# An audio tower on eight cores: the first top-two mixture's norm in two operations a chunk, its last expert after the loop, one wide beta product

## The chip, the cores and the metric

The kernel runs on the 8 cores of one Trainium2 chip. Each core computes one element of the batch from beginning to end and exchanges nothing with the others. The time is the device time of the slowest core, in microseconds (us).

## The reference, cut to what matters

The tower is a token convolution, then four pairs of an attention-like part and a feed-forward part, each added to a residual `h` after a LayerNorm without weights. Order of the stages: token convolution, phazor attention, expert-choice mixture, selective scan, **first top-two mixture** (L1_ffn), full attention, wave feed-forward, window attention, **second top-two mixture** (L3_ffn). The first top-two mixture is

```python
logits = xf @ router_w                      # xf = layernorm(h), (367, 128) on a core; 8 experts
gate_vals, idx = top_k(logits, 2)
gates = softmax(gate_vals)
for e in range(8):
    h = relu(xf @ w1[e] + b1[e]) @ w2[e] + b2[e]          # 128 -> 512 -> 128
    y = (z - mean(z)) * rsqrt(var(z) + 1e-6) * gamma[e] + beta[e]     # z = xf + h
    w = sum(where(idx == e, gates, 0))
    out = out + w[:, None] * y
```

The second one has the same two products and gates per expert, but no norm: `out = out + w[:, None] * (relu(xs @ w1 + b1) @ w2 + b2)`. Everything is float32.

## The kernel before, in words

**Layout.** `g.hidden` is the residual with the 128 features on the partitions and the 367 frames along the free dimension. Inside a mixture the result is kept the other way round: 128 frames on the partitions in three chunks (`CHUNKS` = 3, `PADDED` = 384 frames), each 128 features wide.

**Order of the work.** A stage is a block with one program for each engine, written out by hand; engines meet only at semaphores, and a stage begins on all engines once each has ended the stage before. Nothing is planned by a scheduler. `top_two(nc, g, name, with_norm)` is called twice, with the norm (`moe1`) and, three stages later, without it (`moe3`).

**TensorE (PE) in `top_two`.** After the LayerNorm's products it makes `up(0)`, the router's logits and (with the norm) the rows of `x` turned, then for each expert `e`: `up(e+1)` (L1294: four products of 367 columns) and `down(e)` (L1304: twelve products of 128 columns, four for each chunk). `down(e)` waits for `weighed` to reach `e-1`, so that the accumulator of expert `e-2` is done with the PSUM bank. The seven first experts share two banks by turns; the last expert's three chunks lie in banks 0 to 2. At the end, for each chunk, a product of 8 rows adds beta weighed by the gates (L1334, `w.added`; in `moe3` that is `b2`), and a product with the identity turns `acc` back and adds to the same columns of bank 6 (L1336). With the norm, `keep_clock(nc, g, AT_END)` then issues four idle products (L347, into a spare bank). Every LayerNorm issues `IN_NORM` = 2 such products after each of its three steps.

**VectorE (DVE) in `top_two` with the norm, for each of the first seven experts:** one addition of the PSUM result to `base` (L1432, 384 columns; `base` = x rows + b2), `bn_stats` on three chunks (L1436), `bn_aggr` on three (L1440), then a wait for ScalarE's square root (L1353); `reciprocal` (L1445), times the gate (L1446, both 3 columns), three `tensor_scalar` that take the mean off and multiply by the gated inverse (L1448, one for each chunk), one product with gamma over 384 columns (L1452), one addition to `acc` over 384 columns (L1456). `find_last_stats` (L1416 to L1423: addition, `bn_stats`, `bn_aggr` of the last expert, by chunk) is called in the midst of expert 6, before it waits for its square root. After the loop the last expert's own inverse, three `tensor_scalar` (L1473), gamma (L1476) and three additions to `acc` by chunk (L1478) follow; each of these releases one product L1336. Last, `hidden` gets the result (L1485).

**GpSimd (POOL)** prepares `base` for the experts, two buffers by turns (L1283, both operands in SBUF): for expert `e` it waits for `base_used` to reach `e-1`, and DVE raises `base_used` after its `tensor_scalar` of expert `e-2`. **ScalarE (ACT)** reads the up products with relu and bias (L1347) and makes the square roots (L1353).

**After the stage** full attention begins with a LayerNorm: L365 (centring product), L387, L370, L389, L399, L377, and L402 on DVE, which makes its input. `L385` is the first ACT operation of each LayerNorm.

Of the kernel before, what the change touches and what calls it, by code (L numbers as in the profile page):

```python
# [15 lines left out]
ALU = mybir.AluOpType  # L16
# [3 lines left out]
CORES, IN_LEN, IN_CH, TAPS, DIM = 8, 375, 64, 9, 128  # L20
# [319 lines left out]
IN_NORM, AT_END = 2, 4  # L340


def keep_clock(nc, g, products):


    for _ in range(products):
        nc.tensor.matmul(g.ps[:, SPARE_BANK, 0:DIM], g.ident[:, :], g.centre[:, :], start=True, stop=True)  # L347
# [896 lines left out]
def top_two(nc, g, name, with_norm):  # L1244

    experts, inner = 8, 4
    w = g.moe[name]
    with ExitStack() as ctx:
# [38 lines left out]
        def _(pe):  # L1287
# [43 lines left out]
            pe.wait_ge(gates_copied, 1)  # L1331
            for c in range(CHUNKS):
                out = g.ps[:, OUT_BANK, c * DIM:(c + 1) * DIM]
                nc.tensor.matmul(out, w.added[:, :], gates_t[:, c * DIM:(c + 1) * DIM], start=True, stop=False)  # L1334
                pe.wait_ge(weighed, experts + c)
                ins = nc.tensor.matmul(out, acc[:, c, :], g.ident[:, :], start=False, stop=True)  # L1336
            ins.then_inc(turned, 1)
            if with_norm:
                keep_clock(nc, g, AT_END)
# [34 lines left out]
        def _(dve):  # L1374
# [35 lines left out]

            def find_last_stats():
# [14 lines left out]
            for e in range(last):  # L1426
# [3 lines left out]
                if with_norm:  # L1430
# [11 lines left out]
                    if e == last - 1:  # L1442
                        find_last_stats()
                    dve.wait_ge(std_ready, e + 1)
                    done(nc.vector.reciprocal(std[:, :], std[:, :]))  # L1445
                    done(nc.vector.tensor_tensor(std[:, :], std[:, :], gates[:, :, e], ALU.mult))  # L1446
                    for c in range(CHUNKS):
                        ins = nc.vector.tensor_scalar(y[:, c, :], src[:, c, :], mv[:, c, 0:1], std[:, c:c + 1],  # L1448
                                                      ALU.subtract, ALU.mult)
                    ins.then_inc(base_used, 1)  # L1450
                    dve.wait_ge(base_used, e + 1)
                    ins = nc.vector.tensor_tensor((y if e else acc)[:, :, :], y[:, :, :],  # L1452
                                                  w.gamma[:, e, :].unsqueeze(1).broadcast_to(wide), ALU.mult)
                    if e:
                        done(ins)
                        ins = nc.vector.tensor_tensor(acc[:, :, :], acc[:, :, :], y[:, :, :], ALU.add)  # L1456
# [11 lines left out]
            if with_norm:  # L1468
                dve.wait_ge(std_ready, experts)
                done(nc.vector.reciprocal(last_std[:, :], last_std[:, :]))  # L1470
                done(nc.vector.tensor_tensor(last_std[:, :], last_std[:, :], gates[:, :, last], ALU.mult))
                for c in range(CHUNKS):
                    ins = nc.vector.tensor_scalar(y[:, c, :], base[last % 2][:, c, :], last_mv[:, c, 0:1], last_std[:, c:c + 1],  # L1473
                                                  ALU.subtract, ALU.mult)
                done(ins)
                done(nc.vector.tensor_tensor(y[:, :, :], y[:, :, :], w.gamma[:, last, :].unsqueeze(1).broadcast_to(wide), ALU.mult))  # L1476
                for c in range(CHUNKS):
                    nc.vector.tensor_tensor(acc[:, c, :], acc[:, c, :], y[:, c, :], ALU.add).then_inc(weighed, 1)  # L1478
            else:
                for c in range(CHUNKS):  # L1480
                    dve.wait_ge(down_ready, experts + c)
                    nc.vector.scalar_tensor_tensor(acc[:, c, :], last_out(c), gates[:, c, last:experts], acc[:, c, :], ALU.mult,
                                                   ALU.add).then_inc(weighed, 1)
# [719 lines left out]
```

## Time and profile before

| | |
|---|---|
| median of 2 runs | 700.85 us (700.01 to 701.68) |
| the profiled execution, own time | 700.02 us |
| its span on the slowest core (core 0) | 698.2 us |
| spans of the cores 0 to 7 | 698.2, 697.5, 696.4, 696.7, 696.8, 697.0, 696.4, 693.3 us |
| mean granted TensorE clock of the cores | 0.848 to 0.875 |
| busy shares of core 0: PE, DVE, ACT, POOL | 75%, 76%, 44%, 34% |

The span runs from a core's first to its last instruction; the 1.8 us between it and the execution's own time lie around it. The granted clock of TensorE has two levels here, 1.0 (2.4 GHz) and 0.5 (1.2 GHz). A matmul of float32 appears as two records, so "x24" is twelve products. Idle time before an instruction stands in square brackets with what ended it.

### The profile page before, as it was taken

Reading aid. Unit: us, or ns where it says so; the run is one execution under the profiler, and the core shown is the slowest. Engines: PE = TensorE matmul, PEld = TensorE weight load, DVE = VectorE, ACT = ScalarE, POOL = GpSimd, SP = SyncE. Lnnn points to the kernel's source line nnn. Section 1 sums busy time; section 2 is a strip of 40 time slices with the busy share of each in tenths; the row PEclk is TensorE's granted clock in tenths of the full one; section 3 lists DMA queues with packets and bytes.
Section 4 is the critical chain, followed back from the end, with each engine's and each line's share of the span. In section 5 each row is a group of like instructions: output and inputs, shape, how many; then the busy total and the mean of one; then the engine's idle time right before and its main releaser. Section 6 shows DMA issues by size and latency. Waiting matters only on the chain. (4 is left out here: it accounts for less than half of the span.)

```text
span 698.2 us, 7479 instructions; the slowest of 8 cores (693.3 to 698.2 us)
## 1 busy us (share of the span) xinstructions
PE 523.7 (75%) x2298; PEld 287.5 (41%) x2298; DVE 530.3 (76%) x977; ACT 306.9 (44%) x678; POOL 238.5 (34%) x261
## 2 busy tenths in 40 slices
PE   6867667776778777897277778997898366667997
PEld 3523223232333332554033335786644211126776
DVE  7679999999999998474999996578252799943311
ACT  4354644433640000435456552542114498865441
POOL 5796692685655420200366660121200000000000
PEclk9868999999895858999589999999669755559999
DMA  5300000000000000560000000000420000000000
GB/s 125 117 7 0 0 0 1 0 1 1 0 1 0 0 0 1 140 246 1 0 1 0 0 1 1 2 0 1 131 112 1 0 1 0 1 0 1 1 1 11
DMA packets 8122, 15.90 MB, mean 23 GB/s; under 512 B 3889, under 2 KB 6674, under 8 KB 7314
## 3 DMA queue, kind: packets, MB, share of 16 engines
q1 hardware_dynamic: 8082, 15.42, 6.9%
q8 instruction: 18, 0.29, 0.2%
q14 instruction: 22, 0.18, 0.1%
HBM read 15.23 MB, written 0.19 MB: 22 GB/s over the span
## 5 line engine op out<-in xcount | busy, mean ns | idle before, releaser
L520 PE MATMUL ps<-phz_state,ident 128*128 128x368 f32 x256 | 116.9, 588 | 18.4 <-DVE phz_z L787 17.0
L704 POOL TENSOR_TENSOR phz_state<-phz_u,phz_drive 128x736 f32<-128x736 f32 x64 | 101.3, 1616 | 43.4 <-DVE phz_u L771 41.7
L807 DVE TENSOR_TENSOR_SCAN ps<-ps,phz_state 128x384 f32<-128x384 f32 x128 | 115.4, 948 | 0.1
L520 PEld LDWEIGHTS ps<-phz_state,ident 128*128 128x128 f32 x256 | 52.5, 226 | 60.6 <-issue 33.4
L1795 PE MATMUL ps<-wave_wav,wave_pick 128*32 128x367 f32 x256 | 42.8, 819 | 33.8 <-ACT wave_wav L1818 33.8
L1144 POOL TENSOR_TENSOR ssm_h<-ssm_u,ssm_b_lane 128x734 f32<-128x734 f32 x32 | 51.7, 1618 | 31.5 <-DVE ssm_hc L1210 19.9
L778 DVE TENSOR_TENSOR phz_state<-ps,phz_turn 128x736 f32<-128x736 f32 x64 | 59.2, 925 | 2.2
L511 PE MATMUL ps<-phz_v_parts,phz_to_lanes 96*128 96x367 bf16 x64 | 22.6, 366 | 49.8 <-DVE phz_u L771 49.8
L1218 DVE TENSOR_TENSOR_SCAN ssm_h<-ps,ssm_h 128x734 f32<-128x734 f32 x32 | 53.9, 1686 | 1.6 <-POOL ssm_h L1144 1.1
L1304 PEld LDWEIGHTS ps<-moe_w,moe_hid 128*128 128x128 f32 x384 | 45.2, 192 | 3.8 <-issue 0.5
L1077 PE MATMUL ps<-ssm_hc,ident 128*128 128x367 f32 x128 | 46.7, 489 | 0.0
L1304 PE MATMUL ps<-moe_w,moe_hid 128*128 128x128 f32 x384 | 45.4, 275 | 0.3 <-DVE moe_acc L1456 0.3
L1907 POOL MEMSET win_mask<- 128x256 f32 x1 | 0.3, 312 | 126.5 <-issue 126.5
L1294 PE MATMUL ps<-normed,moe_w 128*128 128x367 f32 x128 | 42.6, 476 | 0.5 <-DVE normed L402 0.5
L130 ACT ACTIVATE phz_prod<-phz_turn 128x32 f32<-128x32 f32 (+1 forms) x192 | 41.5, 306 | 2.3 <-POOL phz_turn L124 2.2
L1347 ACT ACTIVATE moe_hid<-ps,moe_b 128x367 f32<-128x367 f32 x64 | 33.6, 563 | 19.2 <-PE ps L1294 18.2
L771 DVE SCALAR_TENSOR_TENSOR phz_u<-ps,phz_vb,phz_k_rep 128x367 f32<-128x367 f32 x64 | 37.3, 592 | 4.2 <-PE ps L511 4.2
L511 PEld LDWEIGHTS ps<-phz_v_parts,phz_to_lanes 96*128 96x128 bf16 x64 | 6.1, 100 | 82.0 <-DVE phz_u L771 70.4
L1812 ACT ACTIVATE wave_wav<-wave_idx,wave_minus_pi 128x2208 f32<-128x2208 int32 x16 | 34.2, 2134 | 6.1 <-DVE wave_idx L1872 6.1
L1795 PEld LDWEIGHTS ps<-wave_wav,wave_pick 128*32 128x32 f32 x256 | 9.6, 158 | 65.9 <-ACT wave_wav L1818 42.5
L787 DVE TENSOR_TENSOR phz_z<-ps,phz_q_rep 128x368 f32<-128x368 f32 x64 | 34.1, 533 | 3.3 <-PE ps L520 3.3
L1058 PE MATMUL ps<-ssm_bc_parts,ssm_pick_bf 96*128 96x367 bf16 x32 | 10.6, 332 | 30.8 <-DVE ssm_hc L1210 22.5
(427 smaller groups left out, 980.8 us busy)
## 6 DMA issues: line engine op xcount, KB each, us to landing
moe_w<-in_moe_w SPq DMA_DIRECT2D x4, 2048.0 KB
moe_w<-in_moe_w SPq DMA_DIRECT2D x2, 1024.0 KB, 6.7
phz_wk<-in_wk_w SPq DMA_DIRECT2D x1, 512.0 KB
phz_wq<-in_wq_w SPq DMA_DIRECT2D x1, 512.0 KB
moe_gamma<-in_moe_gamma SPq DMA_DIRECT2D x1, 512.0 KB
moe_b<-in_moe_b SPq DMA_DIRECT2D x1, 512.0 KB
tok_w<-in_tok_kernel SPq DMA_DIRECT2D x1, 256.0 KB, 3.4
ssm_w_in<-in_ssm_w_in SPq DMA_DIRECT2D x1, 256.0 KB, 2.7
```

What stands on the lines that cost most here:

```text
L130: ins = self.nc.scalar.activation(self.products(c, m)[:, :, tile, :], self.turn[:, :, tile, 0:m], ACT.Copy, scale=self.turn[:, c, tile, n ...
L520: ins = nc.tensor.matmul(g.ps[:, Z_BANK, 0:TILES * SPAN].rearrange("p (a c) -> p a c", c=SPAN), g.ident[:, :], state[h % 2][:, part, c, :, ...
L704: ins = nc.gpsimd.tensor_tensor(state[h % 2][:, :, c, :, TERMS:], u[h % 2][:, :, c * SPAN:(c + 1) * SPAN].unsqueeze(1).broadcast_to(shape) ...
L771: stt(u[h % 2][:, t, 0:FRAMES], g.ps[:, v_bank(n), 0:FRAMES], g.vbias[:, n:n + 1], k_rep[h % 2][:, :], ALU.add, ALU.mult).then_inc(u_done, 1)
L778: tt(state[h % 2][:, :, c, :, TERMS:], scanned_state()[:, :, :, TERMS:], g.turn_tab[pair % TABLES][:, :, side * TILES:(side + 1) * TILES, ...
L807: nc.vector.tensor_tensor_scan(g.ps[:, STATE_BANK + part, 0:SCANNED], decays(h), mine, 0.0, ALU.mult, ALU.add).then_inc(scanned, 1)
L1077: ins = nc.tensor.matmul(g.ps[:, Y_BANKS[k], 0:FRAMES], g.ident[:, :], hc[st % RING][:, k, :], start=(st == 0), stop=(st == states - 1))
L1144: nc.gpsimd.tensor_tensor(h[st % 4][:, :, :], u[:, :, :], b_lane[st % RING][:, :].unsqueeze(1).broadcast_to([DIM, parts, FRAMES]), ALU.mul ...
L1218: nc.vector.tensor_tensor_scan(flat, d_a[st % sides], flat, 0.0, ALU.mult, ALU.add).then_inc(scanned, 1)
L1294: nc.tensor.matmul(g.ps[:, k, 0:FRAMES], w.w1[:, e, k * DIM:(k + 1) * DIM], x[:, 0:FRAMES], start=True, stop=True).then_inc(up_ready, 1)
L1304: ins = nc.tensor.matmul(out, hid[e % 2][:, k, c * DIM:(c + 1) * DIM], w.w2[:, e, k, :], start=(k == 0), stop=(k == inner - 1))
L1795: ins = nc.tensor.matmul(g.ps[group * rows:(group + 1) * rows, SUM_BANK, 0:FRAMES], g.wave_pick[:, part, n * rows:(n + 1) * rows], wav[b % ...
```

## The change

In the norm branch of `top_two`, on DVE:

- A new function `leave_mean` replaces the first half of an expert's norm: three `scalar_tensor_tensor`, (src - mean) * gamma, one for each chunk, issued directly after `bn_aggr`, before the wait for the square root. It raises `base_used`.
- The gated inverse is applied in the second operation: three `scalar_tensor_tensor`, y * std + acc, one for each chunk (for expert 0 a `tensor_scalar` into `acc`). The wide products with gamma and the wide additions are gone.
- `find_last_stats` moves from the midst of expert 6 to after the loop; the last expert then does the same two operations, and each chunk's second one raises `weighed`.

On PE, the three 8-row products with `w.added` become one of 384 columns ahead of all accumulations, in both mixtures. With the norm, 12 idle products (`IN_TAIL`) follow it, and the idle products at the end become `IN_NORM` (2) where they were `AT_END` (4).

```diff
--- before.py
+++ after.py
@@ -337,7 +337,7 @@
 
 
 SPARE_BANK = 3
-IN_NORM, AT_END = 2, 4
+IN_NORM, AT_END, IN_TAIL = 2, 4, 12
 
 
 def keep_clock(nc, g, products):
@@ -1329,14 +1329,16 @@
                                                start=True, stop=True)
                     ins.then_inc(gates_turned, 1)
             pe.wait_ge(gates_copied, 1)
+            nc.tensor.matmul(g.ps[:, OUT_BANK, 0:PADDED], w.added[:, :], gates_t[:, :], start=True, stop=False)
+            if with_norm:
+                keep_clock(nc, g, IN_TAIL)
             for c in range(CHUNKS):
-                out = g.ps[:, OUT_BANK, c * DIM:(c + 1) * DIM]
-                nc.tensor.matmul(out, w.added[:, :], gates_t[:, c * DIM:(c + 1) * DIM], start=True, stop=False)
                 pe.wait_ge(weighed, experts + c)
-                ins = nc.tensor.matmul(out, acc[:, c, :], g.ident[:, :], start=False, stop=True)
+                ins = nc.tensor.matmul(g.ps[:, OUT_BANK, c * DIM:(c + 1) * DIM], acc[:, c, :], g.ident[:, :], start=False,
+                                       stop=(c == CHUNKS - 1))
             ins.then_inc(turned, 1)
             if with_norm:
-                keep_clock(nc, g, AT_END)
+                keep_clock(nc, g, IN_NORM)
 
         @block.scalar
         def _(act):
@@ -1408,6 +1410,14 @@
             def last_out(c):
                 return g.ps[:, c, 0:DIM]
 
+            def leave_mean(src, mean, e):
+
+                dve.wait_ge(var_ready, e + 1)
+                for c in range(CHUNKS):
+                    ins = nc.vector.scalar_tensor_tensor(y[:, c, :], src[:, c, :], mean[:, c, 0:1], w.gamma[:, e, :],
+                                                         ALU.subtract, ALU.mult)
+                ins.then_inc(base_used, 1)
+
             def find_last_stats():
 
                 dve.wait_ge(base_ready, experts)
@@ -1439,21 +1449,17 @@
                     for c in range(CHUNKS):
                         ins = nc.vector.bn_aggr(mv[:, c, :], stats[:, c, :])
                     ins.then_inc(var_ready, 1)
-                    if e == last - 1:
-                        find_last_stats()
+                    leave_mean(src, mv, e)
                     dve.wait_ge(std_ready, e + 1)
                     done(nc.vector.reciprocal(std[:, :], std[:, :]))
                     done(nc.vector.tensor_tensor(std[:, :], std[:, :], gates[:, :, e], ALU.mult))
+                    dve.wait_ge(base_used, e + 1)
                     for c in range(CHUNKS):
-                        ins = nc.vector.tensor_scalar(y[:, c, :], src[:, c, :], mv[:, c, 0:1], std[:, c:c + 1],
-                                                      ALU.subtract, ALU.mult)
-                    ins.then_inc(base_used, 1)
-                    dve.wait_ge(base_used, e + 1)
-                    ins = nc.vector.tensor_tensor((y if e else acc)[:, :, :], y[:, :, :],
-                                                  w.gamma[:, e, :].unsqueeze(1).broadcast_to(wide), ALU.mult)
-                    if e:
-                        done(ins)
-                        ins = nc.vector.tensor_tensor(acc[:, :, :], acc[:, :, :], y[:, :, :], ALU.add)
+                        if e:
+                            ins = nc.vector.scalar_tensor_tensor(acc[:, c, :], y[:, c, :], std[:, c:c + 1], acc[:, c, :],
+                                                                 ALU.mult, ALU.add)
+                        else:
+                            ins = nc.vector.tensor_scalar(acc[:, c, :], y[:, c, :], std[:, c:c + 1], None, ALU.mult)
                 else:
                     for c in range(CHUNKS):
                         weight = gates[:, c, e:e + 1]
@@ -1466,16 +1472,15 @@
 
             dve.wait_ge(weighed, last)
             if with_norm:
+                find_last_stats()
+                leave_mean(base[last % 2], last_mv, last)
                 dve.wait_ge(std_ready, experts)
                 done(nc.vector.reciprocal(last_std[:, :], last_std[:, :]))
                 done(nc.vector.tensor_tensor(last_std[:, :], last_std[:, :], gates[:, :, last], ALU.mult))
+                dve.wait_ge(base_used, experts)
                 for c in range(CHUNKS):
-                    ins = nc.vector.tensor_scalar(y[:, c, :], base[last % 2][:, c, :], last_mv[:, c, 0:1], last_std[:, c:c + 1],
-                                                  ALU.subtract, ALU.mult)
-                done(ins)
-                done(nc.vector.tensor_tensor(y[:, :, :], y[:, :, :], w.gamma[:, last, :].unsqueeze(1).broadcast_to(wide), ALU.mult))
-                for c in range(CHUNKS):
-                    nc.vector.tensor_tensor(acc[:, c, :], acc[:, c, :], y[:, c, :], ALU.add).then_inc(weighed, 1)
+                    nc.vector.scalar_tensor_tensor(acc[:, c, :], y[:, c, :], last_std[:, c:c + 1], acc[:, c, :], ALU.mult, ALU.add
+                                                   ).then_inc(weighed, 1)
             else:
                 for c in range(CHUNKS):
                     dve.wait_ge(down_ready, experts + c)
```

## Rows read from the trace of the kernel before

**Rows 1.** Windows of core 0: length, busy of PE, PEld, DVE, ACT, POOL, PEclk, DMA
```profile
441.00:482.00 41.00, 40.71 (x250) 32.57 (x248) 30.78 (x103) 20.69 (x43) 10.18 (x8) 1.00 0.00 1
...
485.40:488.80 3.40, 0.00 (x0) 0.00 (x0) 3.12 (x14) 0.30 (x1) 0.00 (x0) 1.00 0.00 0
...
488.90:496.20 7.30, 5.39 (x18) 4.20 (x18) 2.50 (x8) 0.00 (x0) 0.00 (x0) 0.50 0.00 0
```

**Rows 2.** Timeline of core 0, experts 2 and 5 of the loop: start, length, engine, line
```profile
458.28 2.84 PE L1304 MATMUL ps<-moe_w,moe_hid 128*128 128x128 f32 x24
...
461.16 0.56 DVE L1432 TENSOR_TENSOR moe_base<-moe_base,ps 128x384 f32<-128x384 f32 x1 [0.98 <-PE ps L1304]
...
478.87 2.84 PE L1304 MATMUL ps<-moe_w,moe_hid 128*128 128x128 f32 x24
...
479.18 0.86 DVE L1448 TENSOR_SCALAR moe_y<-moe_base,moe_mv,moe_std 128x128 f32<-128x128 f32 x3
...
480.67 1.24 DVE L1456 TENSOR_TENSOR moe_acc<-moe_acc,moe_y 128x384 f32<-128x384 f32 x1
```

**Rows 3.** Timeline of core 0, the last two experts on VectorE
```profile
482.00 0.56 DVE L1432 TENSOR_TENSOR moe_base<-moe_base,ps 128x384 f32<-128x384 f32 x1
...
482.05 2.92 PE L1304 MATMUL ps<-moe_w,moe_hid 128*128 128x128 f32 x24 [0.34 <-DVE moe_acc L1456]
...
483.53 0.25 DVE L1416 TENSOR_TENSOR moe_base<-moe_base,ps 128x128 f32<-128x128 f32 x1
...
484.11 0.29 DVE L1416 TENSOR_TENSOR moe_base<-moe_base,ps 128x128 f32<-128x128 f32 x1
...
490.24 0.69 DVE L1478 TENSOR_TENSOR moe_acc<-moe_acc,moe_y 128x128 f32<-128x128 f32 x3
```

**Rows 4.** Timeline of core 0, end of the mixture and the next LayerNorm
```profile
490.59 0.79 PE L1336 MATMUL ps<-ident,moe_acc 128*128 128x128 f32 x2 [5.20 <-DVE moe_acc L1478]
...
494.06 1.91 PE L347 MATMUL ps<-centre,ident 128*128 128x128 f32 x8
...
494.31 0.54 DVE L1485 TENSOR_TENSOR hidden<-hidden,ps 128x367 f32<-128x367 f32 x1 [3.38 <-PE ps L1336]
...
496.27 1.56 PE L365 MATMUL ps<-hidden,centre 128*128 128x367 f32 x2 [0.30 <-PEq L1248]
...
502.22 0.54 DVE L402 TENSOR_TENSOR normed<-normed,ps 128x367 f32<-128x367 f32 x1 [1.87 <-PE ps L377]
```

**Rows 5.** Timeline of core 0, LayerNorm ahead of this mixture, clock 1.00
```profile
435.08 0.60 DVE L1239 SCALAR_TENSOR_TENSOR hidden<-normed,ssm_ln,hidden 128x367 f32<-128x367 f32 x1
...
436.23 0.86 PE L365 MATMUL ps<-hidden,centre 128*128 128x367 f32 x2 [0.41 <-PEq L1000]
...
440.01 0.54 DVE L402 TENSOR_TENSOR normed<-normed,ps 128x367 f32<-128x367 f32 x1 [1.03 <-PE ps L377]
```

**Rows 6.** Timeline of core 0: the new operation's form, beside POOL and alone
```profile
445.33 1.95 POOL L1283 TENSOR_TENSOR moe_base<-moe_x_rows,moe_b 128x384 f32<-128x384 f32 x2 [5.50 <-ACT moe_x_rows L1359]
...
445.37 1.00 DVE L1395 SCALAR_TENSOR_TENSOR moe_lg<-moe_first,moe_lg 128x24 f32<-128x24 f32 x1
...
689.00 0.87 DVE L1463 SCALAR_TENSOR_TENSOR moe_acc<-ps,moe_gates,moe_acc 128x128 f32<-128x128 f32 x3 [4.28 <-PE ps L1304]
```

**Rows 7.** Timeline of core 0, end of the second mixture
```profile
691.57 0.48 PE L1334 MATMUL ps<-moe_gates_t,moe_b 8*128 8x128 f32 x2
...
693.64 0.49 PE L1336 MATMUL ps<-ident,moe_acc 128*128 128x128 f32 x2
...
694.17 0.54 DVE L1485 TENSOR_TENSOR hidden<-hidden,ps 128x367 f32<-128x367 f32 x1 [2.14 <-PE ps L1336]
```

**Rows 8.** Timeline of core 1, its attention stage from the LayerNorm's end
```profile
497.27 0.54 DVE L402 TENSOR_TENSOR normed<-normed,ps 128x367 f32<-128x367 f32 x1 [1.03 <-PE ps L377]
...
541.05 0.20 ACT L385 ACTIVATE wave_ln_root_first<-eps 128x1 f32<-128x1 f32 x1
```

**Rows 9.** Timeline of core 0, where its attention stage ends
```profile
544.34 0.20 ACT L385 ACTIVATE wave_ln_root_first<-eps 128x1 f32<-128x1 f32 x1
```

## The prediction

> **What bounds the kernel now.** I read the page's busy shares first: VectorE 76%, TensorE 75%, so no engine bounds the whole and the stage itself must be read. Its windows [rows 1] show, of 41 us in the loop over the experts, 40.71 in which TensorE is busy at clock 1.00; then 3.4 us in which TensorE does nothing and VectorE is busy for 3.12; then 7.3 us at clock 0.50. The loop fills TensorE, the end of the stage is VectorE's chain, and TensorE does what follows at half its clock.
>
> The timeline shows that VectorE, too, is full in the loop. `down` begins at 458.28 for expert 2 and at 478.87 for expert 6: (478.87 - 458.28)/4 = 5.15 us for an expert on TensorE. VectorE's additions L1432 stand (482.00 - 461.16)/4 = 5.21 us apart [rows 2, 3]. At expert 2 the addition came 2.88 us after `down` began; at expert 6 it comes 3.13 after, so VectorE has fallen 0.25 us behind. At 482.05 TensorE waits 0.34 us for VectorE, once [rows 3].
>
> **The loop after the change.** Addition, `bn_stats` and `bn_aggr` take 482.00 to 483.53, with the semaphore behind them 1.65 us [rows 3]. Then come three operations of `leave_mean`, the inverse and the gate (0.2 each, 3 columns), and three operations into `acc`. A `scalar_tensor_tensor` of 128 columns takes 0.87/3 = 0.29 us with one source in PSUM [rows 6]. No row has one of 128 columns with all sources in SBUF: one of 367 columns took 0.60 [rows 5], the upper end; a plain addition of 128 columns took 0.25 [rows 3], the lower. I take 0.29, the row nearest in form and width. Sum: 1.65 + 0.88 + 0.4 + 0.87 = 3.8 us. The wait for ScalarE's root costs nothing any more, since `leave_mean` covers it; without that cover it would be 0.3.
>
> Against this stands POOL. Its preparation of `base` now starts right behind `leave_mean`. VectorE operations that read two tensors in SBUF are held beside it: 24 columns took 1.00 us there, as long as one of POOL's own two took (1.95/2 = 0.98) [rows 6], and L1456 takes 1.24 in the loop [rows 2]. So one operation behind `leave_mean`, probably the gate, is held for 0 to 1.0 us. I take 0.85, which makes 4.65 us for an expert. That is below 5.15: VectorE no longer falls behind, and the addition of expert 6 comes at 478.87 + 2.88 = 481.75, 0.25 us earlier. TensorE's 0.34 us go too, but are worth nothing by themselves, since VectorE is later than the last product anyway.
>
> **The tail on VectorE.** From 481.75: 1.65 up to the statistics, 0.88, 0.42 for inverse and gate (POOL has nothing left to do here), 0.9 for `acc`: 485.6. Now comes `find_last_stats`, which stood inside expert 6 before. The last product ends 0.3 earlier than 484.97 [rows 3], so it waits for nothing; moving it leaves its price the same. A chunk takes 0.58 (483.53 to 484.11 [rows 3]) to 0.62, three 1.8, the aggregation 0.35: 487.75. `leave_mean` 0.88 (ScalarE's root beside it), inverse and gate 0.42: first operation into `acc` at 489.05, and TensorE turns that chunk at 489.4 (0.35 later, as 490.59 is later than 490.24 [rows 3, 4]). It was 490.59: 1.2 us gained. Two passes of 384 columns (gamma, `acc`) per expert have gone into operations that were there before.
>
> **TensorE behind it.** Before, six products, two a chunk, run from 490.59 at clock 0.50, the last 0.80 long, and `hidden` is added at 494.31, 3.72 us after the first [rows 4]; that makes 0.72 apart. After, beta is in the bank already and three products follow VectorE at 0.29; at full clock one takes 0.49 [rows 7]. 489.4 + 0.58 + 0.49: addition at 490.5. At half clock it would be about 0.7 later (0.48 apart, as eight records take 1.91, and 0.80 long [rows 4]).
>
> Which of the two, the 12 idle products decide. Twelve products of the same shape take 2.84 us at full clock [rows 2]; with the wide beta product (0.65 to 0.8) TensorE is busy from 484.6 to 488.2 and then idle for 1.2 us instead of 5.2 or so. The clock was still 1.00 through 3.4 idle us before it fell [rows 1]. I take full clock: 494.31 - 490.5 = 3.8 us gained, 1.2 of it VectorE's.
>
> **The border of the stage.** The idle products at half clock end at 494.06 + 1.91 = 495.97, and the next stage's first product starts 0.30 later; VectorE had ended at 494.85 [rows 4]. So the idle products set the border. After, two of them at full clock take about 0.5 and end before VectorE's addition, which then sets it: 490.5 + 0.54 + 0.55 (435.08 + 0.60 to 436.23 [rows 5]) = 491.6, where it was 496.27. That is 4.6 us in all.
>
> **The next stage.** Its LayerNorm took 502.22 - 496.27 = 5.95 us at clock 0.50 [rows 4]; the same steps took 440.01 - 436.23 = 3.78 at 1.00 [rows 5]. So up to 2.2 us more. But the rest of attention takes 544.34 - 502.22 = 42.1 us on core 0 [rows 4, 9] and 541.05 - 497.27 = 43.8 on core 1 [rows 8], where the clock came back sooner and fell sooner: 1.7 us of it may be given back. Bounds 2.2 and 0.5; I take 0.8, nearer to core 1, whose clock was high at the LayerNorm's end as it will be now.
>
> **The second mixture.** Six products from 691.57 to 694.13, 0.41 apart [rows 7], become a wide one and three: 0.65 and 0.18 (0.41 less 0.24, what a change between 8 and 128 rows adds), two steps of 0.24, and 0.49: 693.4. VectorE's chunks are ready before. Gain 0.75, at least 0.4 if the wide product takes 1.0 us, at most 0.9.
>
> **The sum.** 4.6 + 0.8 + 0.75 = 6.15 us. The profiled execution took 700.02 (its span 698.2 and 1.8 around it) and lies 0.83 below the median of the runs. So 693.9 for it, and 700.85 - 6.15 = 694.7 us as a median.
>
> The Trainium skill (VectorE: DVE Perf Modes, section "The perf-mode tier table") says that a float32 `tensor_scalar` in SBUF runs at twice the rate of an operation that reads two tensors, and that speaks against this change, which replaces the one by the other. The trace doesn't bear it out at this width: three of L1448 take 0.86 us [rows 2], three of L1463 0.87 [rows 6]. If 64 of 128 cycles (0.07 us, an estimate from that page) were lost on each of the 12 new operations of the tail, the sum would be 5.3 and the time 695.5.
>
> **The rivals.** (1) *The clock falls all the same.* Only five products stand between two idle stretches, 1.2 us ahead of them and 1.0 us at the border. For it: the next LayerNorm follows thinly, too, and the fall on core 0 came behind a single idle stretch, at 488.9 [rows 1]. Against: each new stretch is a third of that. The gain at the border is then 3.9 to 4.6, that of the next stage nothing: 695.5 to 696.2. (2) *VectorE becomes the bound of the loop*, and the kernel slower than before. An expert has six new operations; if one costs 0.29 + d, the expert takes 4.65 + 6d. Above 5.15, from d = 0.083, this costs 6d - 0.5 on each of six experts and 11d in the tail, 47d - 3.0 together. It eats the gain from d = 0.19, 0.48 us an operation. At the upper end of 0.60 [rows 5] it costs 11.6: 706.3. For it: three tensors in SBUF, and a hold by POOL on this very form [rows 6]. Against: POOL works once an expert, and can hold one operation for 1 us. (3) *It is given back later.* Where the clock falls in attention and in the windows stage depends on when they begin; all of the LayerNorm's gain and 2 us more may go: 697.5. (4) *The idle products are in the way*, so that they don't do what they are said to. At half clock they would end 5.8 us after 485.4, at 491.2, and the turn would wait for them: about 697. Against: the clock is 1.00 there. (5) *`tensor_scalar` was really the quicker operation*: the rows give the two the same 0.29 us [rows 2, 6]; if the new one took a quarter more, 0.07, the twelve of the tail would take 0.8 us more, 695.5.
>
> **How the numbers follow.** The forecast gets 0.55, the rivals 0.22, 0.03, 0.13, 0.02 and 0.05. The low end has 2.2 in the next stage and 0.9 in the second mixture, 7.7 us in all, and 0.8 for the scatter of the runs: 692.4. The high end takes in rivals 1, 4 and 5 and most of 3: 698.2. About 2% (14 us) is what a measurement of this kernel tells from no change, and no case of weight goes so far: faster 0.01, within 0.98, slower 0.01.
>
> **What would show it.** Right: clock 1.00 from the loop to the end of the next LayerNorm; three L1336 within 1.1 us, the first at about 489.4; `hidden` added near 490.5; L365 near 491.6 and the LayerNorm's last step 3.8 us later; the six new operations 0.29 us each and one small one near 1 us beside POOL; additions 5.15 us apart. Wrong: additions over 5.2 us apart, clock 0.50 near 491, an attention stage as long as before.

## The result and the profile after

| | before | after |
|---|---|---|
| median of the runs | 700.34 us (698.81 to 704.2, 10 runs) | 693.56 us (691.09 to 722.12, 11 runs) |
| ratio, 95% interval | | 0.9896 (0.9871 to 0.992) |
| the profiled execution, own time | 700.02 us | 696.10 us |
| spans of the cores | 693.3 to 698.2 us | 686.4 to 694.3 us |

The ratio is 7.3 us off 700.85; the two medians lie 6.8 us apart. In a few executions the cores of one die show a lower granted clock and the time is longer (722.12 is one): medians and ranges here include them, ratios leave them out, and stretches read from traces leave out such cores.

The two traces were cut at the first ACT operation of each LayerNorm (L385), on every core. Means over eight cores, in us:

| stretch | before | after |
|---|---|---|
| mixture, to the addition of expert 6 | 45.78 | 45.55 |
| to the first of the last expert's operations into `acc` | 54.03 | 52.53 |
| from there to the addition to `hidden` | 4.07 | 1.46 |
| from that addition to L365 | 1.96 | 1.08 |
| whole mixture | 60.04 | 55.04 |
| attention stage (LayerNorm in it: 5.41, then 3.78) | 47.87 | 46.36 |
| wave stage | 85.81 | 85.81 |
| window stage | 15.65 | 15.46 |
| second mixture, to the addition to `hidden` | 49.23 | 48.43 |

Of these means over the cores 5.0 + 1.5 + 0.2 + 0.8 = 7.5 us are gained, where the ratio says 7.3.

Timeline of core 0 after, expert 6 and the end of the mixture, as in [rows 2 to 4] (start, length, engine, line):

```profile
476.74 0.56 DVE L1442 TENSOR_TENSOR moe_base<-moe_base,ps 128x384 f32<-128x384 f32 x1 [0.61 <-PE ps L1304]
...
481.89 0.55 DVE L1442 TENSOR_TENSOR moe_base<-moe_base,ps 128x384 f32<-128x384 f32 x1 [0.60 <-PE ps L1304]
...
484.54 0.16 DVE L1455 TENSOR_TENSOR moe_std<-moe_std,moe_gates 128x3 f32<-128x3 f32 x1
...
485.30 2.94 PE L347 MATMUL ps<-centre,ident 128*128 128x128 f32 x24
485.65 0.29 DVE L1426 TENSOR_TENSOR moe_base<-moe_base,ps 128x128 f32<-128x128 f32 x1
...
487.32 0.32 DVE L1433 BATCH_NORM_AGGREGATE moe_last_mv<-moe_stats 128x2 f32<-128x6 f32 x3
...
487.68 0.88 DVE L1417 SCALAR_TENSOR_TENSOR moe_y<-moe_base,moe_last_mv,moe_gamma 128x128 f32<-128x128 f32 x3
488.47 0.17 DVE L1478 RECIPROCAL moe_last_std<-moe_last_std 128x3 f32<-128x3 f32 x1
...
488.87 0.88 DVE L1482 SCALAR_TENSOR_TENSOR moe_acc<-moe_y,moe_last_std,moe_acc 128x128 f32<-128x128 f32 x3
...
489.28 1.01 PE L1337 MATMUL ps<-ident,moe_acc 128*128 128x128 f32 x6 [1.04 <-DVE moe_acc L1482]
490.13 0.61 PE L347 MATMUL ps<-centre,ident 128*128 128x128 f32 x4
490.33 0.54 DVE L1490 TENSOR_TENSOR hidden<-hidden,ps 128x367 f32<-128x367 f32 x1 [0.58 <-PE ps L1337]
...
491.41 0.85 PE L365 MATMUL ps<-hidden,centre 128*128 128x367 f32 x2 [0.67 <-PEq L1248]
...
495.19 0.54 DVE L402 TENSOR_TENSOR normed<-normed,ps 128x367 f32<-128x367 f32 x1 [1.03 <-PE ps L377]
```

Additions stand 5.15 us apart, and VectorE now waits 0.60 for TensorE ahead of each: the loop is TensorE's alone. The three turned products follow VectorE by 0.41, all within 1.01 us. The idle time of TensorE ahead of them is 1.04 us, where it was 5.20 [rows 4], and the idle products at the border (490.13 to 490.74) end before VectorE's addition does at 490.87.

The groups of lines of core 0 after, 436 to 478 (busy us, mean ns):

```profile
L1283 POOL TENSOR_TENSOR moe_base<-moe_x_rows,moe_b 128x384 f32<-128x384 f32 x7 | 6.9, 999 | 28.3 <-DVE moe_y L1417 22.8 <-ACT moe_x_rows L1361 5.5
L1455 DVE TENSOR_TENSOR moe_std<-moe_std,moe_gates 128x3 f32<-128x3 f32 x5 | 4.9, 978 | 0.2
L1417 DVE SCALAR_TENSOR_TENSOR moe_y<-moe_base,moe_mv,moe_gamma 128x128 f32<-128x128 f32 x15 | 4.4, 348 | 0.2
...
L1459 DVE SCALAR_TENSOR_TENSOR moe_acc<-moe_y,moe_std,moe_acc 128x128 f32<-128x128 f32 x12 | 3.5, 348 | 0.1
```

The gate product L1455, three columns wide, takes 978 ns in the loop, as long as POOL's operation beside it (999), and 0.16 in expert 6, when POOL has nothing left to do.

Windows of core 0 after, as in [rows 1] (length, busy of PE, PEld, DVE, ACT, POOL, then PEclk):

```profile
484.40:488.20 3.80, 3.80 (x28) 3.05 (x26) 3.52 (x17) 0.30 (x1) 0.00 (x0) 1.00 0.01 2
488.20:491.00 2.80, 1.50 (x11) 1.27 (x10) 2.02 (x8) 0.00 (x0) 0.00 (x0) 1.00 0.00 0
491.00:495.70 4.70, 4.06 (x26) 3.28 (x26) 1.41 (x5) 0.94 (x3) 1.86 (x4) 1.00 0.46 151
495.80:506.00 10.20, 9.61 (x48) 4.92 (x48) 6.12 (x10) 2.45 (x3) 3.02 (x1) 1.00 0.95 327
507.00:520.00 13.00, 12.35 (x56) 5.99 (x54) 5.47 (x7) 3.85 (x5) 0.00 (x0) 0.50 0.00 0
```

The clock is 1.00 through the turn and the LayerNorm, on all eight cores. Then, in attention, it falls: the last window, 13.00 us at 0.50, has TensorE busy for 12.35. It falls on every core, but not at the same place in the stage, and the attention stage still ends at different times. Its end on cores 0 and 4 (ScalarE's first operation of the next stage), from the same timeline:

```profile
538.98 0.20 ACT L385 ACTIVATE wave_ln_root_first<-eps 128x1 f32<-128x1 f32 x1
...
534.57 0.20 ACT L385 ACTIVATE wave_ln_root_first<-eps 128x1 f32<-128x1 f32 x1
```

Core 4's mixture ended at 488.50, so its attention took 46.1; core 0's ended at 491.38, 47.6. Six cores took 45.9 to 46.1, cores 0 and 1 took 47.6.

The end of the second mixture on core 0, as in [rows 7]:

```profile
688.81 0.91 PE L1332 MATMUL ps<-moe_gates_t,moe_b 8*128 8x384 f32 x2
...
689.65 0.94 PE L1337 MATMUL ps<-ident,moe_acc 128*128 128x128 f32 x6
690.62 0.54 DVE L1490 TENSOR_TENSOR hidden<-hidden,ps 128x367 f32<-128x367 f32 x1 [1.35 <-PE ps L1337]
```

### The profile page after: what moved, and what is told of

It reads as the page before. It is cut to its first block and busy times, and to the rows that moved or that the text cites. A ratio compares the mean times of both kernels' runs of the same rounds, so it can differ in the third digit from the quotient of the medians.

```text
span 694.3 us, 7517 instructions; the slowest of 8 cores (686.4 to 694.3 us)
## 1 busy us (share of the span) xinstructions
PE 512.4 (74%) x2310; PEld 282.9 (41%) x2310; DVE 529.5 (76%) x984; ACT 307.3 (44%) x678; POOL 236.5 (34%) x261
## 5 line engine op out<-in xcount | busy, mean ns | idle before, releaser
L520 PE MATMUL ps<-phz_state,ident 128*128 128x368 f32 x256 | 108.4, 551 | 22.1 <-DVE phz_z L787 21.1
L520 PEld LDWEIGHTS ps<-phz_state,ident 128*128 128x128 f32 x256 | 48.8, 211 | 60.6 <-issue 30.4
L608 ACT CAST phz_v_parts<-ps 32x367 bf16<-32x367 f32 x24 | 11.0, 456 | 54.8 <-PE ps L504 47.1
```

The costliest lines, as they stand in the source:

```text
L520: ins = nc.tensor.matmul(g.ps[:, Z_BANK, 0:TILES * SPAN].rearrange("p (a c) -> p a c", c=SPAN), g.ident[:, :], state[h % 2][:, part, c, :, ...
```

## The experiments

All edits are to the kernel after. "Stage" is the first mixture, 60.04 before and 55.04 after; "turn" is the stretch from the first of the last expert's operations into `acc` to the addition to `hidden`, 4.07 and 1.46.

### TensorE's part without the idle products

```diff
-IN_NORM, AT_END, IN_TAIL = 2, 4, 12
+IN_NORM, AT_END, IN_TAIL = 2, 4, 0
```

> The changed kernel without its 12 idle products. Theory (the idle products keep TensorE's clock, and the clock is about half of the gain): TensorE idles some 4 us before the turned chunks, the clock is at 0.50 for them on most cores. hidden is added 0.7 us later than in the changed kernel (first acc operation to L1490: 2.2 us where it is 1.46), the next L365 comes 1.8 us behind L1490 where it is 1.08, and the LayerNorm takes 5.9 us where it took 3.8, of which attention gives some 0.5 back. In all 2.4 to 3.5 us slower than the changed kernel, 0.993 to 0.995 of the kernel before. Rival (the gain is VectorE's shorter chain and the wide product, the clock is hidden or given back in attention): 0.990, and the sum of mixture, LayerNorm and attention is within 0.5 us of the changed kernel's.

Measured: 700.96 us, where the kernel before took 707.61 beside it (ratio 0.9858, 0.9777 to 0.9939). The ratio rests on two of the five executions and lies outside the 0.993 to 0.995 that was expected; its interval is too wide to find 1 or 2 us. The trace says more. Timeline of its core 0:

```profile
485.58 0.88 DVE L1482 SCALAR_TENSOR_TENSOR moe_acc<-moe_y,moe_last_std,moe_acc 128x128 f32<-128x128 f32 x3
...
485.99 1.65 PE L1337 MATMUL ps<-ident,moe_acc 128*128 128x128 f32 x6 [3.90 <-DVE moe_acc L1482]
...
487.43 1.06 PE L347 MATMUL ps<-centre,ident 128*128 128x128 f32 x4
487.68 0.54 DVE L1490 TENSOR_TENSOR hidden<-hidden,ps 128x367 f32<-128x367 f32 x1 [1.21 <-PE ps L1337]
...
488.79 1.56 PE L365 MATMUL ps<-hidden,centre 128*128 128x367 f32 x2 [0.30 <-PEq L1248]
```

With 3.90 us of idle time ahead of the turn the clock was 0.50 on six cores (turn 2.10, LayerNorm 5.95). On two it fell only during the turn, at 487.7 on core 2, and was back at 1.00 before the LayerNorm's end (1.9, then 4.3). So of the turn's gain of 2.61 us the wide beta product, made ahead of the wait and not behind it, has 1.97, and the twelve idle products have 0.64. This split holds for this order, the wide product first and the clock still at 0.50: at full clock the same product is worth 0.80 (the second mixture, below), and no run has the idle products without it. To the 0.64 come up to 2.17 us in the LayerNorm; the whole attention stage took 47.85 on the mean of the cores, 1.5 more than with the idle products (46.36). The border is 1.11 us even at half clock: two idle products, ending at 488.49, hardly delay L365.

### Each engine's part alone

First TensorE's part with the VectorE code of before, then VectorE's part with the TensorE code of before:

```diff
             def find_last_stats():
...
-                    leave_mean(src, mv, e)
+                    if e == last - 1:
+                        find_last_stats()
...
+                    ins = nc.vector.tensor_tensor((y if e else acc)[:, :, :], y[:, :, :],
+                                                  w.gamma[:, e, :].unsqueeze(1).broadcast_to(wide), ALU.mult)
```

> TensorE's part of the change alone (wide beta product, 12 idle products, 2 at the end), VectorE as in the kernel before. Theory: VectorE's chain sets the first turned chunk, which comes 1.5 us later than in the changed kernel; TensorE idles 2.3 us where it idles 1.04, so the clock holds on some cores only. hidden is added 54.0 + 1.5 = 55.5 us after the mixture's first ACT operation (before 58.1), LayerNorm 3.8 to 5.9 us: 0.991 to 0.995 of the kernel before. TensorE waits for VectorE at the last expert (0.34 us) as before. Rival (the clock is everything): 0.990. Rival (VectorE's shortening is everything): 0.998, the gain only in the second mixture.

```diff
-            nc.tensor.matmul(g.ps[:, OUT_BANK, 0:PADDED], w.added[:, :], gates_t[:, :], start=True, stop=False)
-            if with_norm:
-                keep_clock(nc, g, IN_TAIL)
...
+                nc.tensor.matmul(out, w.added[:, :], gates_t[:, c * DIM:(c + 1) * DIM], start=True, stop=False)
...
-                keep_clock(nc, g, IN_NORM)
+                keep_clock(nc, g, AT_END)
```

> VectorE's part alone; TensorE as in the kernel before in both mixtures (three narrow beta products, no idle ones before, 4 at the end). Theory: VectorE's chain is as short as in the changed kernel (first acc operation of the last expert 52.5 us after the mixture's first ACT operation, 54.0 before), but the six products run at clock 0.50, 3.7 us, then the border 1.96: L1490 at 56.7 us (58.1 before), nothing gained in LayerNorm and attention nor in the second mixture: 1.4 us, 0.998 of the kernel before. Rival (VectorE was the bound and its shortening brings most of the gain): 0.993 or less.

| | first into `acc` | turn | border | stage | run | ratio |
|---|---|---|---|---|---|---|
| before | 54.03 | 4.07 | 1.96 | 60.04 | | |
| TensorE's part alone | 54.02 | 1.32 | 1.06 | 56.38 | 702.16 | 0.9926 (0.9863 to 0.9989) |
| VectorE's part alone | 52.53 | 4.13 (two cores 3.86, 3.95) | 1.97 | 58.60 (58.33, 58.42) | 704.06 | 0.9958 (0.9899 to 1.0017) |
| both | 52.53 | 1.46 | 1.08 | 55.04 | | 0.9896 |

The two cores in brackets are those where the clock fell only during the turn, not ahead of it.

In the mixture the two are almost independent: 3.66 and 1.44 us, 5.10 together, 5.00 measured. In the next stage they aren't. Core 4 with TensorE's part alone (VectorE's tail is longer there, and so is TensorE's wait):

```profile
487.66 0.94 PE L1337 MATMUL ps<-ident,moe_acc 128*128 128x128 f32 x6 [1.91 <-DVE moe_acc L1480]
488.43 0.61 PE L347 MATMUL ps<-centre,ident 128*128 128x128 f32 x4
...
489.69 1.56 PE L365 MATMUL ps<-hidden,centre 128*128 128x367 f32 x2 [0.65 <-PEq L1248]
```

After 1.91 us of idle time the turn still ran at full clock, but the clock fell at 488.9, and the LayerNorm took 4.6 to 5.95 us on cores 4 to 7. On cores 0 to 3, whose clock stood at 0.81 until about 460 and which are left out of the table, it took 3.78 behind the same gap. With VectorE's shorter tail the gap is 1.04 us, and with 12 or more idle products the clock held into the LayerNorm on every core of every profiled execution with both parts.

### How many idle products

6, 16 and 24 where the change has 12:

```diff
-IN_NORM, AT_END, IN_TAIL = 2, 4, 12
+IN_NORM, AT_END, IN_TAIL = 2, 4, 6
```

> The changed kernel with 6 idle products where it has 12, so that TensorE idles 2.5 us ahead of the turned chunks where it idles 1.04. Theory: as in the run with TensorE's part alone (2.3 us of idle time), the turned chunks still run at full clock (1.46 us to L1490) and the clock falls on most cores in the LayerNorm: LayerNorm 3.8 to 5.9 us. Rival (six are as good as twelve): 3.8 us on all cores.

> The changed kernel with 16 idle products, which end at about the moment when the first turned chunk can start. Theory: nothing changes, 53.99 us to L1490 and clock 1.00 on all cores, since the clock held with 12 already. Rival (a queue of idle products delays the first turned chunk even if it ends in time): L1490 0.2 us later or more.

> The changed kernel with 24 idle products before the turned chunks where it has 12. Theory: they are queued ahead of the turned chunks, so they end at about 5.7 us behind their start and hold the turn back: the first L1337 comes 1.7 us later, L1490 1.6 us later (55.6 us after the mixture's first ACT operation), nothing else changes, the clock is 1.00. Rival (TensorE is not late, the price is hidden): L1490 at 54.0 us.

| idle products | turn | border | stage | LayerNorm |
|---|---|---|---|---|
| 0 | 2.10 on six cores, 1.9 on two | 1.11 | 55.7 and 55.5 | 5.95 on six, 4.3 on two |
| 6 | 1.46 on six, 2.1 on two | 1.08, 1.11 | 55.04, 55.7 | 3.78 on four, 5.9 on four |
| 12 | 1.46 | 1.08 | 55.04 | 3.78 |
| 16 | 1.46 | 1.08 | 55.04 | 3.78 |
| 24 | 2.76 | 1.08 | 56.34 | 3.78 |

One of the cores that lost the clock with 6 (core 2):

```profile
485.65 1.60 PE L347 MATMUL ps<-centre,ident 128*128 128x128 f32 x12
489.63 1.65 PE L1337 MATMUL ps<-ident,moe_acc 128*128 128x128 f32 x6 [2.38 <-DVE moe_acc L1482]
...
492.43 1.56 PE L365 MATMUL ps<-hidden,centre 128*128 128x367 f32 x2 [0.30 <-PEq L1248]
```

and core 0 with 24 (48 records), where the idle products are still running when VectorE's first chunk is ready:

```profile
482.44 5.62 PE L347 MATMUL ps<-centre,ident 128*128 128x128 f32 x48
...
486.02 0.88 DVE L1482 SCALAR_TENSOR_TENSOR moe_acc<-moe_y,moe_last_std,moe_acc 128x128 f32<-128x128 f32 x3
...
487.91 0.83 PE L1337 MATMUL ps<-ident,moe_acc 128*128 128x128 f32 x6
```

Six leave it to chance, twelve and sixteen keep the clock on every core at no cost, and 24 cost 1.30 us. Single runs: 699.55 with 6, 695.98 with 16, 692.21 with 24. The last lies lowest although its stage is the longest. Attention went well on its cores: from L402 on it took 37.8 us on two cores, 40.5 on three, 42.1 on three. With 16 it took 37.8 (two cores), 40.6, 42.1 to 42.3 (four) and 43.8. Core 3 with 16, windows of the attention stage:

```profile
495.80:506.00 10.20, 8.53 (x54) 4.45 (x53) 8.16 (x12) 0.96 (x1) 0.00 (x0) 1.00 0.80 264
506.00:520.00 14.00, 13.06 (x108) 5.99 (x106) 4.75 (x7) 7.95 (x11) 0.00 (x0) 1.00 0.00 1
```

Here the clock never fell, and the same instructions that took 43.8 us on core 0 after took 37.8. A single run of such a kernel says little about a change of 1 us.

### The border: four idle products again

```diff
-                keep_clock(nc, g, IN_NORM)
+                keep_clock(nc, g, AT_END)
```

> The changed kernel with four idle products at the mixture's end, as before, where it has two. Theory after the first runs (at full clock four products end 1.1 us after the last turned one, just past VectorE's addition): the next L365 comes 1.1 to 1.2 us behind L1490 where it is 1.08, so the 0.9 us gained at this border are had by either of the two, a full clock or two products less. Rival (the number of idle products sets the border, as my prediction put it): 1.5 us or more behind L1490.

Border 1.15 on all cores, stage 55.12; one run, 695.29 (701.55 before). At full clock four products cost 0.07 us, and two at half clock 0.03 (the first experiment). Only four at half clock made the border 1.96.

### The second mixture with its narrow products

```diff
+                if not with_norm:
+                    nc.tensor.matmul(g.ps[:, OUT_BANK, c * DIM:(c + 1) * DIM], w.added[:, :], gates_t[:, c * DIM:(c + 1) * DIM],
+                                     start=True, stop=False)
```

> The changed kernel with three narrow products of b2 in the second mixture, as before; the first mixture as changed. Theory: only the last stretch changes: six products 0.41 apart, L1490's counterpart 0.8 us later (49.2 us after that mixture's first ACT operation, 48.4 in the changed kernel), ratio 0.0011 above the changed kernel's 0.990. Rival (the wide product only moves a wait to VectorE's last chunk): no difference in that stretch.

That stretch takes 49.23 again on all cores (48.43 with the wide product), so 0.80 us are the wide product's. The run: 698.46, ratio 0.9887 (0.983 to 0.9944); the interval doesn't resolve it, the trace does.

### The last expert's statistics back inside expert 6

```diff
                     leave_mean(src, mv, e)
+                    if e == last - 1:
+                        find_last_stats()
```

> The changed kernel with the last expert's statistics back inside expert 6, right behind its leave_mean, ahead of its inverse. Theory: VectorE has the same work in another order and never waits, so the last expert's first acc operation stays within 0.1 us of 52.53 us after the mixture's first ACT operation. Rival (the move itself shortened the tail, since the last product's chunks came too late where the statistics stood): 0.3 us later or more, with a wait of VectorE for L1304 ahead of the second or third chunk.

The first operation into `acc` came at 52.38 on every core, 0.15 us earlier than with the move (within 0.1 was expected); stage 54.89. Runs: 692.18 and 699.85. Its core 0:

```profile
484.57 0.31 DVE L1433 BATCH_NORM_AGGREGATE moe_last_mv<-moe_stats 128x2 f32<-128x6 f32 x3
484.80 0.14 DVE L1456 RECIPROCAL moe_std<-moe_std 128x3 f32<-128x3 f32 x1
```

Behind the aggregation stands an operation that doesn't need its result and starts 0.23 us after it; in the kernel after, `leave_mean` needs it and starts 0.36 after (487.32 to 487.68). That would make most of the 0.15. The move is a small loss, not a part of the gain.

### Idle products inside attention

If the clock never fell there, attention would take 37.8 us behind L402 and not 42. First, one idle product behind each plain score unit from the third on:

```diff
+                    if u >= 2:
+                        keep_clock(nc, g, 1, PV_BANKS[1])
```

> The changed kernel with one idle product behind each of the ten plain score units 2 to 11 of full attention, in the bank that is free until the second group's maxima. In the narrow-second run one core kept clock 1.00 through attention and needed 37.8 us from the LayerNorm's end where cores that fell to 0.50 need 42 to 44. Theory (attention's thin products let the clock fall, and that costs 4 us, some of it what the LayerNorm had gained): clock 1.00 until the wave stage, 38 to 39 us for this stretch, 4 us less in all: 0.983 to 0.985 of the kernel before. Rival (the idle products only lengthen TensorE's chain, as attention is bound by maxima and exponentials): 42 us or more at any clock, ratio 0.990 or above.

Then idle products only where TensorE was seen to wait:

```diff
+                    keep_clock(nc, g, 2 if u <= group_units + 1 else 1 if u <= group_units + 3 else 0, free)
...
+                if u == 0:
+                    keep_clock(nc, g, 1, free)
```

> The changed kernel with the last expert's statistics inside expert 6 (0.15 us shorter, as measured) and idle products in attention only where TensorE waits for another engine: 2 ahead of the first scores, 1 behind them, 2 behind the value products, 2 behind each of the plain units 1 to 7, 4 behind the first turned maxima, 1 behind each of the first transposed unit and of the plain units 8 and 9. Theory (attention's length is set by where its own sparse stretch lets the clock fall; idle products cost nothing where TensorE waits, and 4 us where it is the bound, as 37.8 against 41.8 us at clock 1.00 in the last runs): clock 1.00 through attention on every core, 38 to 39.5 us from the LayerNorm's end to the wave stage where the changed kernel has 42.1 to 43.8; 3 to 4 us less in all, 0.984 to 0.986 of the kernel before. Rival (the clock falls in spite of it, and the idle products then run at half clock ahead of the scores): 44 us and more on some cores, as in the run before, and no gain.

Both missed. The first: 705.2 us (692.43 to 706.47). Its ratio, 0.9899 (0.9856 to 0.9943), is no better than the change's and rests on the two shortest of six executions (692.43 and 696.85); the other four took 705.15 to 706.47, and the profiled one of them shows where the time goes. Behind L402 three of its cores kept the clock and took 41.8 us, so that the idle products themselves cost 4.0; two took 43.2, and three 50.7 to 57.1, with the clock low for 20 to 34 us. The second: 710.78 (704.11 to 711.62), ratio 1.01 (1.0059 to 1.0141), longer than the kernel before. Three cores kept the clock and took 45.2, the others 56.1 or 63.7. The score products of the second one at full clock, core 0:

```profile
501.26 0.89 PE L1579 MATMUL ps<-att_k,att_q 32*128 32x367 f32 x4
502.08 0.71 PE L347 MATMUL ps<-centre,ident 128*128 128x128 f32 x4
502.72 0.89 PE L1579 MATMUL ps<-att_k,att_q 32*128 32x367 f32 x4
```

A unit takes 1.46 us here, 0.82 for the scores and 0.64 for two idle products. Without them seven of VectorE's maxima on core 0 after take 5.89 us (from 502.58), 0.84 each, against 0.82 for a unit's scores: the wait of TensorE at a unit was far shorter than the 0.64 put into it. And once the clock fell it stayed low for long; a window of core 4:

```profile
500.30:540.80 40.50, 39.85 (x140) 21.07 (x140) 11.27 (x13) 4.86 (x6) 0.00 (x0) 0.51 0.08 30
```

No version was found that beats the kernel after by more than the 0.15 us of the stage.

## Why the prediction was right, and where it was off

The time forecast was 694.7 us, the median measured 693.56, inside the range; the likeliest case came about. The mechanism was right; the gain was put too low, 6.15 us where the ratio gives 7.3, and nearly all of that lies in two terms. The profiled execution took 696.10 where 693.9 was forecast for it, for a reason that is given under "given back later". The steps:

- **The loop.** The addition of expert 6 came 0.23 us earlier (45.78 to 45.55), where 0.25 had been worked out. An expert takes VectorE 4.55 us (5.15 less 0.60), forecast 4.65; the held operation was indeed the gate product: 0.98 us where it takes 0.16 alone, a delay of 0.82 where 0.85 was taken. The Trainium skill (SBUF — State Buffer, section "Who interferes with whom") says that a VectorE instruction with two SBUF inputs contends with a GpSimd instruction that reads SBUF; the trace agrees, 978 ns beside POOL and 0.16 us without it.
- **The tail.** From that addition to the first operation into `acc`: forecast 7.30, measured 6.98. Each group of three operations was put down at its whole length, 0.88, while the next operation starts 0.79 behind its start (487.68 to 488.47), and the statistics' chunks follow each other at 0.51 to 0.53, where [rows 3] had shown 0.58. VectorE's gain up to that point was so 1.50 us, not 1.2.
- **The turn.** Forecast 1.45, measured 1.46 with the clock 1.00 on all cores: 2.6 us gained, of which the wide product has 2.0 and the idle ones 0.6, taken in that order. One reading of before was wrong, without harm to the sum: five products, not six, ran from 490.59 on. The first beta product had run at 484.90, ahead of the wait, and the 0.72 from one to the next is (493.48 - 490.59)/4. The border: forecast 1.1, measured 1.08. The idle products did set it before, but the prediction changed their number and the clock at once; either alone is enough, as four at half clock were needed for the 1.96.
- **That moving the statistics leaves the price the same** failed, by 0.15 us.
- **The second mixture.** Forecast 0.75, measured 0.80, the whole of it the wide product's. The turned ones began 0.84 behind its start, where 0.65 and 0.18 had been put.
- **The next stage is the term that was mis-sized.** The LayerNorm took 3.78 us as said, but of the bounds 2.2 and 0.5 the value taken, 0.8, was near the wrong end: the mean gain is 1.5 (47.87 to 46.36). I took it from core 1 before, whose clock was high at the LayerNorm's end too, and read the LayerNorm's 2.17 from core 0 alone; on the mean of the cores it gained 1.6 (5.41 to 3.78), and the rest of attention gave back 0.1 (42.44 to 42.55) where I had taken 1.4. Six cores took 45.9 to 46.1. Cores 0 and 1 took 43.8 behind L402, as core 1 had before.
- **Sum.** 5.0 + 1.5 + 0.8 = 7.3, and 0.2 in the window stage by chance of the clock, where 4.6 + 0.8 + 0.75 = 6.15 was forecast. Of the missing 0.4 of the mixture 0.3 are the tail, the missing 0.7 is attention.

The rivals:

- **The clock falls all the same:** not with twelve products, on no core. With six it did, on two of eight cores at the turn and on two more in the LayerNorm, and with VectorE's long tail in the LayerNorm. It was nearer than the full clock on eight cores makes it look. What I had set against it, the clock still at 1.00 through 3.4 idle us, was core 0's alone: before, the clock fell 2.5 (core 7) to 3.5 us (core 0) after TensorE had gone idle.
- **VectorE becomes the bound:** no. Three of the new operations take 0.88 us; each is 348 ns long and overlaps the next.
- **Given back later:** on core 0 alone. There the LayerNorm's 2.17 us are met by 1.67 more in the rest of attention, 0.72 more in the wave stage and 1.89 in the window stage. (On core 1 the same stretches took what they had taken before, and it kept its LayerNorm's 0.7.) In the profiled execution core 0 is the slowest (694.3, the others 686.4 to 691.1); it had also begun the mixture 1.9 us or more later than the others, at 436.34, and that execution lies 2.5 us above the median.
- **The idle products are in the way:** not 12, nor 16. With 24 they are, for 1.30 us.
- **`tensor_scalar` was the quicker one:** three of the new operation take 0.88 us, three of the old took 0.86 [rows 2]. The Trainium skill (VectorE: DVE Perf Modes, section "The perf-mode tier table") says that a float32 `tensor_scalar` in SBUF runs at twice the rate of an operation that reads two tensors. The loss that this would have made here did not come about, but the traces agree with the rate by the column. Core 0 after, min/median/max in ns:

```profile
L1462 DVE TENSOR_SCALAR moe_acc<-moe_y,moe_std x3: 279/279/286, 453.8 to 454.2; 128x128 f32<-128x128 f32 x3
...
L1160 DVE TENSOR_SCALAR ssm_uc<-ssm_u,ssm_conv_w,ssm_cols x2: 468/469/470, 322.7 to 325.0; 128x367 f32<-128x367 f32 x2
...
L1235 DVE TENSOR_SCALAR hidden<-hidden,ssm_ln x1: 402/402/402, 430.7 to 430.7; 128x367 f32<-128x367 f32 x1
```

With one scalar for each partition (L1462, L1235) `tensor_scalar` takes 279 ns at 128 columns and 402 at 367; with two it takes 342 (L1448 before) and 469; the new form takes 348 and 600 [rows 5]. From 128 to 367 columns the old form grows by 127 ns and the new one by 252, twice as much. So the old operation was the quicker one by its columns and lost that to its second scalar (63 to 67 ns). At 128 columns the exchange is even; at 367 it would cost 0.13 us an operation. Why the second scalar costs this isn't shown.

**What decides how long attention takes** can be ordered, though no run here could steer it. On every core the clock changes between 1.00 and 0.50 only at moments that lie whole multiples of one fixed step apart, and the kernel doesn't set where they lie. Take the 56 cores, in eight kernels, that ran the unchanged attention code and had clock 1.00 through the LayerNorm, and sort them by where L402 falls between two such moments. Their times behind L402 then form bands that follow each other without an exception: 42.1 us, 37.8, 40.5, 37.8, 40.7, 43.8, then 42.3 falling to 42.0. How much of the LayerNorm's gain attention keeps is therefore in part a matter of luck in its starting moment, and the value taken for it could not be sure from two cores of one trace. What stays open is why each place gives its band, and what lets the clock fall there at all.

## What to carry to other kernels

Where a wait for another engine ends a stage and TensorE has work on both sides of it, look at the granted clock behind the wait: a dozen idle products that end before the wait does cost nothing, and here they were worth 0.6 us at the turn and 1.5 in the next stage; products that don't need the awaited data, as the beta product, belong ahead of it (2.0 us at half clock, 0.8 at full). Count them so that a rest of idle time stays (here 12 or 16; 24 were in the way, 6 left it to chance), and shorten the other engine's chain as well, since the clock held on every core behind 1.04 us of idle time and not behind 1.91 or 2.38. Don't fill the many short waits of an engine that is nearly busy: the products cost more than the waits held. Before one operation takes another's place, compare the two at the width that is used: here they were even at 128 columns and wouldn't have been at 367.

## What the runs showed of the hardware that was not expected

- The same attention code, on cores that entered it alike at clock 1.00, took 37.8 us when the clock never fell, 40.5 when it fell 15.8 us behind L402 and came back at 22.6, 40.7 when it fell at 11.6 and came back near 21.8, 42.0 to 42.3 when it fell at 6.7 to 11 and came back near 24, and 43.8 when it fell at 11.4, came back at 25.0 and fell again at 38.7. On core 0 after it fell while TensorE was busy with products of 32 rows, and a window of 13.00 us at 0.50 has TensorE busy for 12.35; in one run it was low for 40.5 us, of which 39.85 were busy.
- Two idle products between products of 32 rows cost 0.64 us, where two products of that shape among their own kind take 0.47 (12 in 2.84 [rows 2]).
- A product of three columns with two sources in SBUF took 0.98 us beside POOL, six times as long as without it. Six experts of eight paid this and it cost nothing, as VectorE had 0.60 us to spare; in a loop that VectorE bounds, the delay would show in the time.
- A second scalar for each partition made `tensor_scalar` 63 to 67 ns longer (342 for 279 at 128 columns, 469 for 402 at 367), as much as it had ahead of `scalar_tensor_tensor` at 128 columns (348).
